# The first tile state of the next group opened ahead of the attention residual and closed in feed-forward tile 0

## The edit

The state at tile 0 is cut in two. Its opening (product with b, product of the state before with its c) is issued by VectorE after the last pair of heads and ahead of the first residual add; its close (floor and scan) stays behind the products of tile 0. TensorE's two broadcast matmuls for it move from tile 0 to behind the first six projections and the transposes of the last pair's weights. GpSimd and ScalarE keep their order. In the three groups that have a next one this concerns state 9.

```diff
             def unit(g, n):
+                unit_open(g, n)
+                unit_close(g, n)
+
+            def unit_open(g, n):
 
                 steps.start(g * NS + n)
@@
                 steps.mark(V.tensor_tensor(v[:, :, :], u[g % 2][:, :, :], b, ALU.mult))
                 if n:
                     times_c(g, n - 1)
+
+            def unit_close(g, n):
+
                 if not act_floors(g, n):
@@
                 dve.wait_ge(*s.at("out_done", g * 16))
+                for n in states(TILE0, ahead):
+                    unit_open(g + 1, n)
                 for j in range(2):
@@
                     for n in states(TILE0 + m, ahead):
-                        unit(g + 1, n)
+                        if m:
+                            unit_open(g + 1, n)
+                        unit_close(g + 1, n)
@@ TensorE
                 weights_t(g, HP - 1)
+                for n in states(TILE0, ahead):
+                    send(g + 1, n)
                 project(g, 0, 1)
                 context(g, HP // 2 - 1, 0)
@@
                 for m in range(MT):
-                    now = states(TILE0 + m, ahead)
+                    now = states(TILE0 + m, ahead and m > 0)
```

## The computation

```python
def _ssm_core(x, ...):                  # x = layernorm(x)
    xc = silu(causal_conv(x) + conv_b)
    dt, B_ssm, C_ssm = softplus(...), proj[..., 128:144], proj[..., 144:]
    log_dA = jnp.maximum(dt[..., None] * A, LOG_EPS)
    dBx = dt[..., None] * B_ssm[:, :, None, :] * xc[..., None]
    log_dBx = jnp.log(jnp.maximum(dBx, 1e-38))
    ...                                 # h[t] = exp(log_dA[t]) * h[t-1] + exp(log_dBx[t])
    y = jnp.einsum('bts,btds->btd', C_ssm, h) + D_param * xc

x = x + _L0_attn_ref(_layernorm(x), ...)            # the state space block, 16 states
x = x + _L0_xattn_ref(_layernorm(x), ctx_512, ...)  # cross attention, 16 heads
x = x + _L0_ffn_ref(_layernorm(x), ...)             # 8 experts, the best 2, and a shared one
```

## The kernel as it stood

| | before |
|---|---|
| time, median of 3 runs | 1020.91 us (1019.82 to 1026.07) |
| the profiled execution | 1020.74 us, span 1019.0 us |
| PE busy | 858.9 us (84%) |
| DVE (VectorE) busy | 761.2 us (75%) |
| ACT (ScalarE) busy | 470.1 us (46%) |
| POOL (GpSimd) busy | 315.2 us (31%) |

### Profiler output for the unedited kernel

One profiled execution on the slowest core, in us unless ns is written; L12 is line 12 of the kernel. 1 busy time (PEld: TensorE's weight loads), 2 busy tenths in 40 slices (PEclk: granted clock), 3 DMA queues, 4 the chain that ended last, 5 costly groups with the idle time before them and its releaser, 6 DMA issues. The chain is left out here.

```text
span 1019.0 us, 12015 instructions
## 1 busy us (share of the span) xinstructions
PE 858.9 (84%) x4156; PEld 595.1 (58%) x4156; DVE 761.2 (75%) x1005; ACT 470.1 (46%) x1177; POOL 315.2 (31%) x195
## 2 busy tenths in 40 slices
PE   2369877799997779699997879999977798999898
PEld 1254345455576558355675657566765585667786
DVE  3799998898979995898879897789678944342432
ACT  3665583365645544256735434345344522443221
POOL 4032330123321672123312671233215720001122
PEclk9769865799997999799988899999978999999899
DMA  9035941021102323311103223311022333210341
GB/s 295 14 142 206 367 172 32 32 85 43 60 1 72 99 83 134 92 64 52 42 1 99 79 76 117 122 62 60 4 69 84 101 114 96 81 42 21 99 137 60
DMA packets 43997, 92.01 MB, mean 90 GB/s; under 512 B 8032, under 2 KB 19552, under 8 KB 43328
## 3 DMA queue, kind: packets, MB, share of 16 engines
q1 hardware_dynamic: 43936, 91.23, 27.5%
HBM read 76.02 MB, written 15.20 MB: 90 GB/s over the span
## 5 line engine op out<-in xcount | busy, mean ns | idle before, releaser
L1372 PE MATMUL bank<-x_hi,w_hl 128*128 128x512 f32 x752 | 271.0, 423 | 22.7 <-DVE region L1207 12.0
L551 POOL TENSOR_TENSOR y<-y,h 128x1024 f32<-128x1024 f32 x62 | 152.5, 2459 | 207.8 <-DVE h L1124 207.1
L1372 PEld LDWEIGHTS bank<-x_hi,w_hl 128*128 128x128 f32 x752 | 147.1, 196 | 64.9 <-issue 34.0
L1124 DVE TENSOR_TENSOR_SCAN h<-da,v 128x1024 f32<-128x1024 f32 x64 | 155.4, 2427 | 5.9
L616 ACT ACTIVATE region<-bank 128x512 f32<-128x512 f32 x116 | 69.1, 597 | 184.2 <-PE bank L1504 125.8
L1372 PE MATMUL bank<-x_lo,w_hl 128*128 128x512 f32 x376 | 151.9, 404 | 0.0
L564 POOL TENSOR_TENSOR region<-region 128x512 f32<-128x512 f32 x52 | 85.6, 1646 | 178.6 <-ACT region L616 144.2
L1180 DVE TENSOR_TENSOR region<-bank,rope_q 128x1024 f32<-128x1024 f32 x96 | 115.7, 1222 | 25.6 <-PE bank L1372 23.3
L1504 PE MATMUL bank<-region,n_mat 128*64 128x512 f32 x512 | 121.0, 616 | 15.3 <-DVE x L1296 9.8
L748 ACT ACTIVATE region<-bank,sm_s 128x64 f32<-128x64 f32 x256 | 76.2, 323 | 51.0 <-DVE sm_s L1192 51.0
L1630 PE MATMUL bank<-w,region 128*128 128x256 f32 x416 | 99.1, 385 | 0.0
(11 more groups left out here) (185 smaller groups left out, 1275.5 us busy)
## 6 DMA issues: line engine op xcount, KB each, us to landing
w_hl<-w_split SPq DMA_DIRECT2D x52, 512.0 KB, 4.0
w_hl<-w_split SPq DMA_DIRECT2D x32, 768.0 KB, 4.4
w<-in_w SPq DMA_DIRECT2D x52, 128.0 KB, 2.5
w_split<-w_hl SPq DMA_DIRECT2D x8, 768.0 KB, 3.3
x<-in_w SPq DMA_DIRECT2D x13, 256.0 KB, 10.4
x_raw<-in_x SPq DMA_DIRECT2D x4, 512.0 KB, 5.1
region<-in_wq SPq DMA_DIRECT2D x1, 2048.0 KB, 10.9
w_split<-x_hi SPq DMA_DIRECT2D x4, 512.0 KB, 5.1
```

Source lines behind the costliest of these rows:

```text
L551: nc.gpsimd.tensor_tensor(y[:, :, :], y[:, :, :], h[:, n % SLOTS], ALU.add).then_inc(s["y_add"], 1)
L1124: steps.link(V.tensor_tensor_scan(h[:, n % SLOTS].rearrange("p k t -> p (k t)"), da[:, n % 2].rearrange("p k t -> p (k t)"), v[:, :, :].re ...
L1372: last = mm(b, l, r, start=i_ == 0, stop=i_ == len(pairs) - 1)
```

## Timing with the edit

Run time went down by 0.61%.

| | before | after |
|---|---|---|
| time, median of 10 runs each, side by side | 1022.08 us (1019.82 to 1026.07) | 1014.59 us (1012.09 to 1019.46) |
| ratio | | 0.9939, 95% interval 0.9921 to 0.9956 |
| span of the profiled execution | 1019.0 us | 1011.7 us |
| PE busy | 858.9 us | 852.7 us |
| DVE busy | 761.2 us | 761.6 us |

The kernel is 0.6% faster: 6.2 us by the ratio, 4.5 to 8.1 us by its interval, while the two medians differ by 7.5 us. VectorE does the same work as before (761.6 against 761.2 us); what changed is when.

The account below looks back on a forecast made before the run. TensorE sets the end up to the attention residual, VectorE from the routing on. Per group 2.26 - 0.43 = 1.8 us, 5.5 us for three: 1020.9 - 5.5 = 1015.4, with collisions 1015.8 us, between 1012.5 and 1019.8.

Parts of the forecast that it names:

- The opening fits into the wait: Ahead of the first residual add: state 9's two products, 2.26 us, fit into VectorE's 2.47 us of idle time.
- The tiles get the 2.26 us: Tile 0 loses 2.26 us of VectorE work; nothing ahead of state 15 takes it back, and TensorE's later queue moves forward.
- The price on TensorE is 0.43 us a group: Two broadcast matmuls ahead of projections and contexts without slack make residual, normalisation and routing about 0.43 us later.
- VectorE works through tiles and states back to back: From the routing on, VectorE sets the end, working through feed-forward tiles and states without a gap.
- Collisions take off a little: VectorE and GpSimd collisions fall differently, so the forecast goes from 1015.4 to 1015.8 us.
- The way to a loss: Tiles 1 to 8: ScalarE's decays or GpSimd's products come no earlier, costs stay, some 1 us a group; about 1024 us.
- the gain comes from taking the matmuls out of tile 0: Rival for the matmuls moved alone: at least half of the gain stays, ratio 0.997 or less; no chance given.
- it is enough to take the products out of tile 0, wherever to: Rival for products ahead of the router: ratio near 0.994, residual to router's end no longer; no chance given.
- The dose: Each product taken out of tile 0 is worth its 1.13 us a group, less the matmuls' cost.

## Review

### Why the prediction was right

The forecast was 5.5 us less for the three groups that prepare a next one, set at 5.1 for collisions, which is 1015.8 us. Measured were 1014.6 us against 1022.1 us in medians; by the ratio of 0.9939 (0.9921 to 0.9956) the gain is 6.2 us. **The main cause is that two VectorE products of a state, 2.3 us in each of three groups, left a stretch in which VectorE is busy for 90 to 95% of the time (the feed-forward tiles, from the router's end to the transposes of y), and went into idle time of VectorE ahead of the attention residual.** The three stretches fell from 189.85 to 182.79 us, by 7.06 us or 2.35 us a group, and with the changed kernel run once more by 6.8 us. Less the 0.24 us a group by which the residual comes later, 7.06 us leave 6.3 us.

- *The opening fits into the wait.* Right. Idle time before the residual add fell from 2.47 to 0.33 us in the first two groups and from 2.81 to 0.66 us in the third; the products end before the last projection. Putting the floor of v (0.69 us) there as well used up the rest, and the residual came 0.2 us later.
- *The tiles get the 2.26 us.* Right in the main: 2.35 us a group, of which 2.1 us is VectorE's work and the rest a wait that happened to be shorter in the third group (below). Behind the tiles TensorE waited 4.25 us for the last y add before and 4.27 us after, so it moved with VectorE.
- *The price on TensorE is 0.43 us a group.* Right in kind, too high in size. With the two matmuls moved alone the wait before the residual grew by 0.35 us, as the second of two contexts came 0.1 us closer to the first, and with the whole change the residual add comes 0.24 us later after the scan ahead of it (2.72 against 2.48 us). With the matmuls moved alone the kernel took 1.0013 times the time of before (0.9992 to 1.0034), so that part gives no gain.
- *VectorE works through tiles and states back to back.* Too strong. Ahead of tile 6 it waits 1.7 to 3.0 us for ScalarE's activation of TensorE's product. This takes nothing of the gain back: before it starts that product TensorE has itself waited 2.62 us for VectorE, before and after the change, so the wait moves with VectorE, and its length goes with TensorE's clock. The rows stand below the list.
- *Collisions take off a little.* Right: VectorE's busy time in the tiles fell by 6.3 us instead of 6.8. They fell out both ways. The floor of v in tile 1 of the second group took 0.69 us before and 1.64 us after, when GpSimd's product came to stand beside it; in tile 0 it went from 0.88 to 0.69 us. The three stretches gained 2.17, 1.39 and 3.50 us. Nearly all of that spread is the wait ahead of tile 6, which was 1.72, 2.49 and 2.99 us before and 1.72, 2.99 and 1.71 us after; VectorE's busy time fell by 2.17, 1.89 and 2.23 us.
- *The way to a loss* (ScalarE's decays or GpSimd's products hold the tiles back). It didn't happen: ScalarE's decays do not hold VectorE up in tiles 0 to 4, where it has no idle time before an instruction, in either trace.

The wait ahead of tile 6 in the changed kernel, first and second group (start us, us, instruction, [idle before <-releaser]):

```profile
349.47 0.40 PE L1383 MATMUL bank<-x_lo,w_hl 128*128 128x512 f32 x1
351.46 0.69 DVE L1214 SCALAR_TENSOR_TENSOR region<-region,bank 128x512 f32<-128x512 f32 x1 [1.72 <-ACT region L765]
```

```profile
570.77 0.63 PE L1383 MATMUL bank<-x_lo,w_hl 128*128 128x512 f32 x1
573.78 0.69 DVE L1214 SCALAR_TENSOR_TENSOR region<-region,bank 128x512 f32<-128x512 f32 x1 [2.99 <-ACT region L765]
```

The granted clock in TensorE's matmuls ahead of it was 1.00 of full speed (2.4 GHz) in the first case and 0.50 (1.2 GHz) in the second.

Two rivals were tested. That the gain comes from taking the matmuls out of tile 0, where TensorE stood at a low clock (0.50 granted during the pair, second group) and then waited 1.86 us for the next product, is refuted by the matmuls moved alone (no faster). That it is enough to take the products out of tile 0, wherever to, is refuted by the products put ahead of the router: in the two groups in which VectorE has no idle time there the stretch from the residual to the router's end took 24.20 us (22.64 and 23.26 before), in the third, which has idle time, 21.92 us (22.57 before). That kernel's ratio was 0.9963 (0.9943 to 0.9983), which by itself would hardly tell it from the change.

The dose agrees within the tiles: none of the opening -0.7 us, one product -2.6 or -3.5 us, two -7.1 or -6.8 us, two and the floor -10.4 us. Two products put ahead of the router gave -4.5 us there, out of line by longer waits for ScalarE. VectorE's busy time in the tiles puts all seven in order: +1.0, -2.0 and -2.9, -6.3, -5.3 and, ahead of the router, -5.9, and -8.1 us. The total times agree less well. The product with c alone gave a ratio of 0.9998 (0.9975 to 1.0020), the product with b alone 0.9944 (0.9922 to 0.9966), for the same work moved; about 0.998 was expected of both. In the traces the two differ outside the tiles, and why is open; so the totals alone do not show the dose. Differences of 0.2% between kernels of this kind are better read from the stretch concerned than from the total.

Part of that noise is TensorE's granted clock. The stretch from the residual add to the router's end in the second group, before the change and after it (columns: from:to, length, busy us of PE, PEld, DVE, ACT, POOL, granted clock, DMA share, GB/s):

```profile
519.87:543.13 23.26, 21.23 (x100) 18.44 (x98) 17.50 (x59) 6.92 (x12) 1.40 (x2) 0.71 0.08 23
```

```profile
517.38:539.30 21.92, 16.84 (x98) 14.52 (x96) 17.39 (x59) 7.22 (x12) 1.41 (x2) 0.92 0.08 25
```

In the third group it is the other way round:

```profile
729.30:751.87 22.57, 18.82 (x100) 16.09 (x98) 11.73 (x55) 6.92 (x12) 1.40 (x2) 0.85 0.09 24
```

```profile
725.35:748.60 23.25, 21.05 (x98) 18.39 (x96) 11.72 (x55) 6.91 (x12) 1.41 (x2) 0.71 0.08 23
```

Nothing of the router changed, and at a granted clock of 0.71 the stretch takes 23.3 us, at 0.92 it takes 21.9 us. So 1.3 us of the 7.3 us between the two spans goes with the clock in the second group, and 0.7 us of it comes back in the third. The changed kernel run once more had 22.79 us at 0.85 in the second group, so such differences come without any change of the kernel. Matmuls of the same loop took 0.41 us at the low level (0.50 granted) and 0.28 us at the high one (1.00). The page "TensorE: Matmul & The Clock Gate" of the Trainium skill says in its section "What's actually happening" that the clock has two levels and that the number of slow matmuls at the start of a kernel differs from run to run of the same kernel. The two levels agree with this case's trace, and here the run-to-run difference shows in the middle of the kernel too (0.92 and 0.85 in the same stretch of the changed kernel).

### What to carry to other kernels

Look for an idle stretch of the engine that later becomes the bottleneck, and fill it with work of that engine that is already possible; the gain is what leaves the busy stretch, less what the feeding engine pays, and it ends when the idle stretch is full (here at two products and the floor, when the residual add had no wait left). Cut the unit of work so that a part fits, and cost the feeder's share by moving it alone. Moving work out of a busy stretch is worth less where it lands in the path again, and a gain of half a per cent is best verified in the stretch that it should shorten.

### What the runs showed of the hardware

A floor on VectorE (a maximum with a constant, one input from SBUF, 1024 elements a partition) takes 0.69 us, a product of a tile from SBUF and one from PSUM 1.21 us. Beside a GpSimd product the same floor takes 1.64 us. VectorE and GpSimd in tiles 1 and 3 of the second group after the change:

```profile
544.84 2.43 POOL L551 TENSOR_TENSOR y<-y,h 128x1024 f32<-128x1024 f32 x1
546.28 1.21 DVE L1099 TENSOR_TENSOR h<-h,bank 128x1024 f32<-128x1024 f32 x1
547.21 1.29 POOL L564 TENSOR_TENSOR region<-region 128x512 f32<-128x512 f32 x1
547.41 1.64 DVE L1123 TENSOR_SCALAR v<-v 128x1024 f32<-128x1024 f32 x1
...
556.90 2.69 POOL L551 TENSOR_TENSOR y<-y,h 128x1024 f32<-128x1024 f32 x1
557.46 4.28 DVE L1131 TENSOR_TENSOR_SCAN h<-da,v 128x1024 f32<-128x1024 f32 x1
```

The product with a PSUM operand keeps its 1.21 us whether GpSimd's y add runs beside it or not (the y add ran from 544.84 to 547.27). A scan (two inputs from SBUF) takes 2.29 us by itself and up to 4.28 us when a y add of GpSimd already runs, as in the last two rows. The Trainium skill, page "VectorE: DVE Perf Modes", section "Mode 2×_2P — use both read ports for one tensor", explains that an operation with a single SBUF tensor can use both read ports for it and so runs at twice the rate, while one with two tensors can't; the 0.69 against 1.21 us agree in kind, at 1.75 times the rate. The page "GPSIMD Engine Reference" of the Trainium skill, section "1. Specifications", names such operations, and those with two SBUF inputs, among those that contend with GpSimd for the shared SBUF interface; the 1.64 and the 4.28 us agree.
